# Key features of a linear attention on TensorE: products of 32 rows and 128 columns in four row groups, instead of 64 rows and 256 columns in two

## The diff under test

The rows of the key's half g are taken in four groups of 32 instead of two of 64. Each group is multiplied by its 128 feature columns instead of 256, and goes to a PSUM bank of its own, so that both tiles of a round lie in the same four banks. `feat` is laid out to match. The semaphore on features now tells of a round and not of a tile, and VectorE's wait for the Relus is for all four of a round. TensorE waits before a round for the first two Relus of the round before.

```diff
--- before.py
+++ after.py
@@ -918,12 +918,12 @@
 HP = NH2 // 2
 VW = 2 * HD2
 QUAD = 32
+RG = P // QUAD
 ROUNDS = KT // 2
 FBANKS = (0, 1, 2, 4, 5, 6)
 EXPONENTS = 5
 BW = 2 * HD2 + 2
 FG = 512
-FH = FG // 2
 F32R = mybir.dt.float32r
 
 
@@ -959,7 +959,7 @@
         ctx_r = sb("ctx_r", [KP, 2, KT, D])
         t_hi, t_lo = t_parts = core.t_parts
         w_all = core.w_all
-        feat_sum = w_all[0:KP, 0:2, :]
+        feat_sum = w_all[0:KP, 0:2, :].rearrange("p a (b n) -> p (a b) n", b=2)
         wk_parts, wv_parts, wf_parts = core.wk_parts, core.wv_parts, core.wf_parts
         b_k, mask2 = core.b_k, core.mask2
         mask_now = sb("mask_now", [KP, KT])
@@ -975,7 +975,7 @@
         mask_add = turn_store[:, 0:LK]
         prob_t = turn_store[0:KP, :].rearrange("p (t q) -> p t q", t=KT)
         k_hi, k_lo = k_parts = parts("k", [P, 2, LK])
-        feat = sb("feat", [KP, 2, 2, 2, FG])
+        feat = sb("feat", [KP, 2, RG, 4 * P])
         v_now = sb("v_now", [KP, 2, 2, HP, VW])
         sums_sb = sb("sums_sb", [P, 512])
         sem = core.sem
@@ -1117,27 +1117,24 @@
                 if u == 0:
                     pe.wait_ge(k_lo_ready, Z + 6 * (b + 1))
                     pe.wait_ge(scored, 1)
+                else:
+                    pe.wait_ge(feat_act, Z + 2 * KT * b + 4 * u - 2)
                 for x in range(2):
                     t = 2 * u + x
-                    if u > 0:
-                        pe.wait_ge(feat_act, Z + 2 * KT * b + 4 * u + 2 * x - 4)
                     for g in range(2):
+                        at = slice((2 * x + g) * P, (2 * x + g + 1) * P)
                         for y, (k, wt) in enumerate(split(k_parts, wf_parts)):
-                            for h in range(2):
-                                r = slice(h * SP, (h + 1) * SP)
-                                ins = pe.matmul(ps[0:KP, bank_of(u, 2 * x + h), g * FH:(g + 1) * FH],
-                                                k[r, g, t * KP:(t + 1) * KP], wt[r, h * FH:(h + 1) * FH],
+                            for r in range(RG):
+                                rows = slice(r * QUAD, (r + 1) * QUAD)
+                                ins = pe.matmul(ps[0:KP, bank_of(u, r), at],
+                                                k[rows, g, t * KP:(t + 1) * KP], wt[rows, r * P:(r + 1) * P],
                                                 start=(y == 0), stop=(y == 2))
-                    ins.then_inc(feat_mm, 1)
+                ins.then_inc(feat_mm, 2)
 
             def quad_of(p, at):
 
                 r = (p % 4) * QUAD
                 return ps[r:r + VW, 7, at + p // 4 * P:at + (p // 4 + 1) * P]
-
-            def columns_of(p):
-
-                return p // 4 * FH + p % 2 * P
 
             def add_sums(b, u):
 
@@ -1147,9 +1144,9 @@
                 pe.wait_ge(v_sb, Z + ROUNDS * b + u + 1)
                 for x in range(2):
                     for p in range(HP):
-                        at = columns_of(p)
+                        at = (2 * x + p // 4) * P
                         ins = pe.matmul(quad_of(p, 0), v_now[:, u % 2, x, p, :],
-                                        feat[:, u % 2, x, p % 4 // 2, at:at + P],
+                                        feat[:, u % 2, p % 4, at:at + P],
                                         start=(u == 0 and x == 0 and p < 4), stop=False, skip_group_check=True)
                 ins.then_inc(sum_mm, 1)
 
@@ -1157,10 +1154,10 @@
 
                 pe.wait_ge(key_summed, Z + KT * (b + 1))
                 for p in range(HP):
-                    at = columns_of(p)
+                    at = p // 4 * P
                     r = (p % 4) * QUAD
                     ins = pe.matmul(ps[r:r + 1, 7, 2 * P + p // 4 * P:2 * P + (p // 4 + 1) * P], ones[:, :],
-                                    feat_sum[:, p % 4 // 2, at:at + P],
+                                    feat_sum[:, p % 4, at:at + P],
                                     start=False, stop=False, skip_group_check=True)
                 ins.then_inc(sum_mm, 1)
 
@@ -1223,11 +1220,10 @@
                 for u in range(ROUNDS):
                     act.wait_ge(sum_mm, Z + (ROUNDS + 1) * b + u - 1)
                     act.wait_ge(key_summed, Z + KT * b + 2 * (u - 1))
-                    for x in range(2):
-                        act.wait_ge(feat_mm, Z + KT * b + 2 * u + x + 1)
-                        for h in range(2):
-                            act.activation(feat[:, u % 2, x, h, :], ps[0:KP, bank_of(u, 2 * x + h), :], ACT.Relu) \
-                                .then_inc(feat_act, 1)
+                    act.wait_ge(feat_mm, Z + KT * b + 2 * u + 2)
+                    for r in range(RG):
+                        act.activation(feat[:, u % 2, r, :], ps[0:KP, bank_of(u, r), :], ACT.Relu) \
+                            .then_inc(feat_act, 1)
                     if b == 0 and u == 0:
                         exp(0)
 
@@ -1355,15 +1351,15 @@
                         link(dve.memset(ones[:, :], 1.0))
                         link(dve.memset(kv_sums[:, :, :, :], 0.0))
                     for x in range(2):
-                        dve.wait_ge(feat_act, Z + 2 * KT * b + 4 * u + 2 * x + 2)
+                        dve.wait_ge(feat_act, Z + 2 * KT * b + 4 * u + 4)
                         if t + x == 0:
                             dve.wait_ge(sum_mm, Z + (ROUNDS + 1) * b)
                             dve.wait_ge(w_lo_ready, len(weights))
-                            dve.tensor_scalar(feat_sum[:, :, :], feat[:, 0, 0, :, :], mask_now[:, 0:1], None,
+                            dve.tensor_scalar(feat_sum[:, :, :], feat[:, 0, :, 0:2 * P], mask_now[:, 0:1], None,
                                               ALU.mult).then_inc(key_summed, 1)
                         else:
                             dve.wait_ge(key_summed, Z + KT * b + t + x)
-                            dve.scalar_tensor_tensor(feat_sum[:, :, :], feat[:, u % 2, x, :, :],
+                            dve.scalar_tensor_tensor(feat_sum[:, :, :], feat[:, u % 2, :, x * 2 * P:(x + 1) * 2 * P],
                                                      mask_now[:, t + x:t + x + 1], feat_sum[:, :, :],
                                                      ALU.mult, ALU.add).then_inc(key_summed, 1)
                         if each_tile:
```

## What the kernel has to compute

```
k = heads(key, Wk, bk, Sk)          # B=8, NH=16, Sk=1500, HD=16
v = heads(value, Wv, bv, Sk)
k_prime = relu(einsum('bhnd,fd->bhnf', k, Wkf))      # FD=64
k_prime = k_prime * attention_mask[:, None, :, None]
kv = einsum('bhnf,bhne->bhfe', k_prime, v)
k_sum = sum(k_prime, axis=2)
```

## Baseline

| what | before |
|---|---|
| time, median of 3 | 1579.59 us |
| profiled execution, its own time | 1587.02 us |
| its span | 1585.7 us |
| TensorE matmul busy | 1491.9 us, 94% |
| VectorE busy | 1042.1 us, 66% |
| ScalarE busy | 722.3 us, 46% |
| features, line 1128: matmuls, first to last start | 1152, 203.3 to 520.5 us |
| the same stage, 300 to 400 us: TensorE, VectorE, ScalarE busy | 96.53, 84.27, 52.54 us |
| granted TensorE clock, 300 to 400 us | 1.00 |

### One profiled run, no edit

How to read it: one execution, slowest core, us unless ns; L and a number is a source line. 1 busy time by engine, 2 the same in 40 slices (tenths; PEclk the granted TensorE clock), 3 DMA queues, 4 the chain that set the end, 5 groups by cost and what they waited for, 6 DMA issues and landing times.

```text
span 1585.7 us, 29010 instructions
## 1 busy us (share of the span) xinstructions
PE 1491.9 (94%) x11306; PEld 1271.3 (80%) x11306; DVE 1042.1 (66%) x1525; ACT 722.3 (46%) x1275; POOL 216.2 (14%) x218
## 2 busy tenths in 40 slices
PE   6997999999999799988899999999999999989998
PEld 3565677877878699766789899999999999888997
DVE  6685677789898766457775555555555554586665
ACT  2463354544454444331444444444444544454553
POOL 3430030005787000000000000000000000000000
PEclk9999999999999899999999999999999999998999
DMA  6213242121200233100411111111111120123331
GB/s 182 67 52 124 73 146 113 45 118 45 118 1 2 97 114 107 38 1 30 151 43 40 40 40 40 40 46 56 55 40 40 41 66 1 38 90 100 117 118 47
DMA packets 27784, 108.08 MB, mean 68 GB/s; under 512 B 5671, under 2 KB 7847, under 8 KB 23143
## 3 DMA queue, kind: packets, MB, share of 16 engines
q1 hardware_dynamic: 24068, 95.40, 17.8%
q0 software_dynamic: 2624, 7.77, 1.7%
q10 hardware_dynamic: 978, 3.31, 0.6%
HBM read 106.00 MB, written 0.46 MB: 67 GB/s over the span
## 4 chain that ended last, share of the span: by engine, by line
PE 76%; DVE 14%; ACT 4%; issue 3%; DMA 2%; POOL 0%; ACTq 0%; SPq 0%; DVEq 0%; POOLq 0%
PE psum L2039 14%; PE psum L2016 13%; PE psum L2496 10%; PE psum L2511 6%; PE psum L2055 4%; PE psum L1128 4%; PE psum L1110 3%; PE psum L1095 2%; DVE c_w_all L1366 2%; PE psum L1151 2%; PE psum L2104 1%; PE psum L2095 1%; PE psum L1079 1%; PE psum L2026 1%; DVE c_k_lo L1337 1%
## 5 line engine op out<-in xcount | busy, mean ns | idle before, releaser
L2039 PE MATMUL psum<-a_r_hi,a_p_store 125*128 125x256 f32 x1344 | 259.2, 278 | 1.4 <-issue 0.8
L2193 ACT CAST a_p_store<-psum 125x512 fp32r<-125x512 f32 x168 | 98.5, 586 | 284.9 <-PE psum L2055 284.9
L2039 PEld LDWEIGHTS psum<-a_r_hi,a_p_store 125*128 125x128 f32 x1344 | 215.5, 188 | 7.9 <-issue 1.0
L2327 DVE TENSOR_TENSOR a_p_store<-psum,a_p_store 125x512 fp32r<-125x512 f32 x168 | 116.2, 691 | 159.2 <-ACT a_p_store L2193 159.2
L2039 PE MATMUL psum<-a_r_lo,a_p_store 125*128 125x256 f32 x672 | 186.1, 277 | 0.0
L1229 ACT ACTIVATE c_feat<-psum 125x512 f32<-125x512 f32 x192 | 99.1, 604 | 97.6 <-PE psum L1128 95.4
L2039 PEld LDWEIGHTS psum<-a_r_lo,a_p_store 125*128 125x128 f32 x672 | 126.6, 188 | 6.3
L1366 DVE SCALAR_TENSOR_TENSOR c_w_all<-c_feat,c_mask_now,c_w_all 125x1024 f32<-125x1024 f32 x88 | 117.7, 1338 | 20.5 <-ACT c_feat L1229 17.4
L2016 PE MATMUL psum<-a_t_hi,a_q_hi 128*128 128x500 f32 x336 | 129.8, 441 | 0.1
L2305 DVE TENSOR_REDUCE a_neg_max<-psum 128x1 f32<-128x1500 f32 x56 | 96.3, 1720 | 23.3 <-DVE a_inv L2319 19.9
L2016 PE MATMUL psum<-a_t_lo,a_q_hi 128*128 128x500 f32 x336 | 103.5, 389 | 0.0
(11 more groups left out here) (351 smaller groups left out, 3630.4 us busy)
## 6 DMA issues: line engine op xcount, KB each, us to landing
m_w<-in_m_pack SPq DMA_DIRECT2D x64, 448.0 KB, 3.3
c_ctx_t<-in_ctx_t SPq DMA_DIRECT2D x8, 1500.0 KB, 6.6
c_ctx_r<-in_ctx_r SPq DMA_DIRECT2D x8, 1500.0 KB
a_raw<-in_ctx_t SPq DMA_DIRECT2D x8, 1500.0 KB
a_raw<-in_ctx_r SPq DMA_DIRECT2D x7, 1500.0 KB
a_w<-in_a_w SPq DMA_DIRECT2D x32, 256.0 KB, 2.7
w_o<-in_w_o SPq DMA_DIRECT2D x1, 2048.0 KB, 16.8
f_w<-in_f_w SPq DMA_DIRECT2D x2, 1024.0 KB, 5.8
```

The lines of the kernel that those rows point to most:

```text
L2039: ins = pe.matmul(ps[:, 7, 0:D], p[:, t, :], v[:, t, :], start=(t == 0 and m == 0), stop=(t == KT - 1 and m == 2))
L2193: act.copy(p_hi[:, 4 * u:4 * u + 4, :].rearrange("p t n -> p (t n)"), ps[0:KP, 6, :]).then_inc(p_hi_ready, 1)
L2327: dve.tensor_tensor(p_lo[:, p4, :].rearrange("p t n -> p (t n)"), ps[0:KP, 6, :], p_hi[:, p4, :].rearrange("p t n -> p (t n)").bitcast(F32 ...
```

## Measured

Change in run time: +1.7%.

| what | before | after |
|---|---|---|
| time, median | 1580.03 us (4 runs) | 1607.28 us (4 runs) |
| ratio, 95% interval | | 1.0172 (1.0153 to 1.0192) |
| span of the profiled execution | 1585.7 us | 1611.0 us |
| features, first to last start | 203.3 to 520.5 us | 200.2 to 547.2 us |
| from there to the end | 1065.2 us | 1063.8 us |

The kernel is 27 us slower. In the profiled executions the loss lies in the stage that was changed: from the first to the last feature product it takes 347.0 us where it took 317.2, and what follows takes about as long as before.

A forecast was written before the change was run, and what follows sets the result against it. TensorE was taken as the limit by a small margin. Per batch 0.3 us less, 1.5 more or 2.7 more, by feature time, times 8 gave -3, +12 and +21 us; forecast 1595 us, 1.0% slower, range 1573 to 1641 us.

The forecast's parts named there:

- TensorE's limit: In a round of this stage, TensorE's 4.23 us bounds by a small margin; VectorE works 3.35 us and idles 0.95 us.
- another chain: Values, features f, four Relus, two key sums, masked values, back to values: 7.1 us + f for two rounds.
- the features: Feature products of a round on TensorE, 1.61 us before: 1.2 to 1.6 us taken as likeliest after the change.
- four row groups in half the time of two: Features on TensorE fall to about 0.85 us a round; with slack swallowing later Relus, the kernel ends at 1575 us.
- all weight loads one after another: On TensorE, 48 loads take 2.9 us, a round 5.5 us, a batch 8 us longer: about 1641 us.
- the loss of a batch: Six rounds walked through the waits: 0.3 us less, 1.5 more or 2.7 more per batch, times 8.
- the end of a batch: Key sums start about 1.1 us later after the last product, and the next batch's context split hangs on them.

## Review

### Why the prediction was right in direction and short in size

**The main cause.** The kernel became 27 us slower because features are handed over by the round instead of by the tile. With that hand-over alone put into the kernel before, every product left as it was, the kernel took 1612.2 us against 1582.7, 29.5 us more. VectorE's idle time before its key sums rose from 28.6 us to 58.3 us there, and to 58.2 us in the kernel after. TensorE's waits for the masked values rose from 1.4 us to 16.8 us there, and to 17.4 us in the kernel after.

**Right: TensorE's limit had little slack behind it.** The prediction said that later Relus would make another chain the limit: from Relus over key sums and masked values back to values, about 4.3 us a round, where TensorE's own work took 4.23 us. It did: two rounds of that chain took 8.71 us in the kernel after, where two rounds took 8.46 us before.

**Right in size, wrong in reason: the features.** The prediction took 1.2 to 1.6 us a round, because the densest row had a product every 32 ns. A round took 1.49 us. But there is no price per product: with 48 products of 64 rows and 128 columns, in two row groups, a round's features took 2.77 us, 58 ns each. What costs is a set of products that run side by side, 0.11 us with 128 columns and 0.12 us with 256. The count of sets was 12 before and 12 after. Neither 0.85 us (four row groups in half the time of two) nor 2.9 us (all weight loads one after another), the prediction's two other cases, was measured.

**The mis-sized term: the loss of a batch, taken as the same in all eight.** The prediction worked out one batch and multiplied by 8. It gave 2.7 us at features of 1.6 us and about 2.3 us at 1.5. Where VectorE does only this stage's work that was right: batches 1 and 2 lost 2.1 us each on average in the kernel after, with features of 1.49 us, and 2.7 us each with the hand-over alone, with features of 1.61 us. But the sum gave VectorE 3.35 us of work in every round. In batches 3 to 6 it also prepares weights for a later stage, up to 1.6 us in a round, between one key sum and the next. From 420 to 430 us of the kernel before it was busy for 9.93 of 10 us. Those four batches lost 21.5 us of the stage's 29.8 in the kernel after (5.4 us each), 20.8 us with the hand-over alone, and 12.7 us when only VectorE's wait was made coarser. No run took the other work off VectorE, so that this is why those batches lose more is read from the traces and not shown by an experiment.

**Too small in part: the end of a batch.** The prediction let the last key sums of a batch end about 1.1 us later, the time of two more Relus. In the kernel before, the last set of feature products of batch 1 starts at 268.30 us and the last key sum ends at 271.77, 3.5 us on; in the kernel after they stand at 269.78 and 274.96, 5.2 us on. Of these 1.7 us, 1.0 is VectorE's wait for two more Relus: with that wait alone the key sum ended 4.5 us on. The other 0.7 us is ScalarE starting after both tiles instead of after the first. The stretch from a batch's last feature product to the next batch's first grew by 1.7 us behind batch 1, and by the 1.1 us of the prediction behind batches 0 and 2.

**Not foreseen: TensorE's clock.** In the profiled execution of the kernel after, the granted clock fell below 1.00 in several stretches of the stage, 0.54 from 200 to 210 us and 0.74 from 390 to 400, and averaged 0.96 over the stage against 0.99 before. With the hand-over alone and the old products it averaged 0.99 and the loss was as large, so the low clock is not needed to explain the loss. The kernel after has shorter features, 48 rounds x 0.12 = 5.8 us, and lost 13.6 us of full clock against 4.8 us with the hand-over alone. How far these two cancel was not separated.

**What stays open.** No kernel with the 32-row products came back to 1580 us. With the products handed over by tile, and the sums moved between the two tiles, it took 1607.7 us, although TensorE's waits for masked values were down to 1.1 us. TensorE had a wait of 0.8 us for a Relu in each batch instead, and in three of eight batches the clock stood near 0.5 behind it; these took 5.5 to 5.8 us more than in the kernel before, and a batch at full clock 1.3 us more. With the values of round 1 moved ahead of that wait the kernel took 1597.4 us. The wait was still 0.70 us, yet the clock stayed at 1.00 in batches 1 to 7. With products of 64 rows in the first of these two orders and waits of 0.8 us it took 1598.9 us, at a clock of 1.00 in all stretches of the stage. The three profiles with 32-row products lost 13.6, 21.8 and 6.8 us of full clock in the stage, the five with 64-row products at most 5 us. With one profile of each kernel, that the narrower products make a fall of the clock more likely is argued, not shown.

### What to carry to other kernels

Before halving the columns of products that run side by side, look at the distance between two sets in the timeline. If it doesn't scale with the columns, only fewer sets save time, and this change had as many as before.

When a new layout puts two tiles into the same banks, count what it does to the hand-over. Waiting for two tiles instead of one cost 13.5 us here on VectorE alone and 29.5 us with ScalarE and TensorE waiting by the round, too. VectorE idled only 0.95 us of a 4.23 us round in some batches and hardly at all in others. Look for everything that the engine does in each batch before multiplying the loss of one batch by their number, and walk the last round of a batch through the waits as well as the steady ones.

### What the runs showed of the hardware

- The distance between sets of products with 125 weight columns was 0.110 us for four of 32 rows and 128 columns, 0.110 us for two of 64 rows and 128 columns, and 0.118 us for two of 64 rows and 256 columns.
- Cutting a round's 24 products of 64 rows into two blocks with other work between them made each block 0.90 us where half of the whole was 0.81 us. In the same order, blocks of 24 products of 32 rows took 0.81 us, where half of their whole was 0.75 us.
- In three of eight batches of one profile with 32-row products the granted clock stood at 0.50, 0.58 and 0.52 for a stretch of 10 us behind a wait of 0.8 us of TensorE, and 12 value products took 2.37 us instead of 1.61. In two other batches of that profile the same wait left it at 1.00. So did waits of 0.70 us in seven batches of another profile with 32-row products, and waits of 0.8 us in all eight batches of a profile with 64-row products.
